# Attention of a transformer layer in one kernel: the written order of all five engines' work is replaced by another order

### What does this kernel compute?

```python
h = layer_norm(x, ln1_g, ln1_b) * (1 + scale1) + shift1      # shift1, scale1 = split(cond @ ada1_w + ada1_b)
q, k, v = heads(h @ wq + bq), heads(h @ wk + bk), heads(h @ wv + bv)   # 16 heads of 32
q, k = rotary(q), rotary(k)
scores = where(mask, q @ k.T / sqrt(32), -inf)
x = x + merge(softmax(scores) @ v) @ wo + bo
h = layer_norm(x, ln2_g, ln2_b) * (1 + scale2) + shift2      # shift2, scale2 = split(cond @ ada2_w + ada2_b)
out = x + gelu(h @ ff_w1 + ff_b1) @ ff_w2 + ff_b2            # ff is 2048
```

### What was edited?

Another order of the same calls.

Every engine does the same operations on the same buffers as before, and the lists name the same calls. Their order is new in `start` and in all four units. With it go the tables that say which of two banks a projection or a transpose takes, and two more waits on TensorE for the conditioning product, whose bank is also one of the second scores' banks. The first scores of the first unit (0, 1, 2) now come directly behind the gathers. The second conditioning product is spread among the first scores. Projections and first scores of the next unit stand in shorter runs: the first two projections of unit 2, `project(2, 0, 0, 1)` and three quarters of `project(2, 0, 1, 1)`, move from unit 1's list into that of unit 0. On VectorE the maxima of the first unit start with two tiles instead of four before `hi_qk(0, 2)`, and `hi_qk(0, 2)` comes before maxima 2 and 3. The diff, with the lists of the later units and of ScalarE, GpSimd and SyncE left out:

```diff
@@ -227,12 +227,12 @@
         z_done, gelu_done, act_hi_done, act_lo_done = sem("z_done"), sem("gelu_done"), sem("act_hi_done"), sem("act_lo_done")
         part_done, tile_done, x1_biased, out_done, stored = sem("part_done"), sem("tile_done"), sem("x1_biased"), sem("out_done"), sem("stored")
 
-        QK_BANK = ((0, 1, 0, 1), (0, 1, 0, 0), (0, 0, 0, 1), (1, 1, 1, 0))
-        V_BANK = ((0, 0, 0, 0), (0, 1, 0, 1), (1, 1, 0, 0), (0, 0, 1, 1))
+        QK_BANK = ((0, 1, 0, 1), (0, 1, 0, 0), (0, 1, 1, 0), (0, 1, 0, 1))
+        V_BANK = ((0, 0, 0, 0), (0, 1, 0, 1), (0, 0, 1, 1), (0, 1, 0, 1))
         WO_BANK = ((1, 0, 1, 0), (1, 0, 1, 0), (0, 1, 0, 1), (0, 1, 0, 0))
-        NORM_BANK = (1, 1, 0, 1)
-        MAX_BANK = ((1, 1), (0, 0), (0, 1), (1, 0))
-        SUM_BANK = ((0, 0), (1, 0), (1, 1), (0, 1))
+        NORM_BANK = (1, 0, 1, 0)
+        MAX_BANK = ((0, 1), (1, 1), (0, 0), (1, 0))
...
@@ -433,6 +433,8 @@
                     i = GRP * s + hh
                     bank, turns = second_bank(u, i)
 
+                    if u == 0 and i == 1:
+                        pe.wait_ge(ada_copied, 2)
                     if turns == 3 and i == GRP * TT + 2:
                         pe.wait_ge(sum_done, TILES * UNITS)
                     elif due(TILES * u + i - 1):
@@ -443,6 +445,8 @@
             def probs_v(u, half, s):
 
                 g, c = s // TT, s % TT
+                if u == s == 0:
+                    pe.wait_ge(ada_sum_done, 2)
                 if s == 0:
                     pe.wait_ge(v_ready, TT * (u + 1))
...
@@ -512,380 +516,397 @@
                 gather(1, 0)
                 gather(0, 1)
                 gather(1, 1)
+                first_scores(0, 0, 0, 1, 2)
                 pe.wait_ge(raw_done, 2)
-                project(0, 0, 3, 0, range(0, 2))
-                first_scores(0, 0, 0, 1, 2)
-                project(0, 0, 3, 0, range(2, 4))
-                conditioned(1, 0)
+                project(0, 0, 3, 0)
                 first_scores(0, 0, 3)
-                conditioned(1, 1)
-                first_scores(0, 0, 4, 5)
                 pe.wait_ge(raw_done, 3)
                 project(1, 1, 0, 0, range(0, 2))
-                first_scores(0, 0, 6)
-                transpose_conditioned(1)
-                project(1, 1, 0, 0, range(2, 4))
+                first_scores(0, 0, 4)
+                conditioned(1, 0)
+                first_scores(0, 0, 5, 6)
+                project(1, 1, 0, 0, range(2, 3))
+                first_scores(0, 0, 7, 8)
+                conditioned(1, 1)
+                first_scores(0, 0, 9, 10)
+                project(1, 1, 0, 0, range(3, 4))
+                first_scores(0, 0, 11, 12, 13)
                 pe.wait_ge(raw_done, 4)
-                project(1, 1, 1, 0, range(0, 3))
-                first_scores(0, 0, 7, 8)
-                project(1, 1, 1, 0, range(3, 4))
-                first_scores(0, 0, 9, 10, 11, 12, 13, 14, 15)
+                project(1, 1, 1, 0, range(0, 1))
+                first_scores(0, 0, 14, 15)
+                project(1, 1, 1, 0, range(1, 4))
                 pe.wait_ge(raw_done, 5)
-                values(1, 1, 0, 0)
+                transpose_max(0, 0, 0)
                 first_scores(0, 0, 16, 17, 18)
                 pe.wait_ge(raw_done, 6)
-                transpose_max(0, 0, 0)
-                pe.wait_ge(v_ready, 5)
                 transpose_sum(0, 0, 0)
-                first_scores(0, 0, 19)
                 pe.wait_ge(max_lo_done, 1)
-                values(1, 1, 1, 0, range(0, 1))
-                first_scores(0, 0, 20)
-                values(1, 1, 1, 0, range(1, 4))
-                pe.wait_ge(recip_t_done, 1)
-                values(1, 1, 2, 0, range(0, 1))
-                first_scores(0, 0, 21)
-                values(1, 1, 2, 0, range(1, 2))
-                first_scores(0, 0, 22)
-                values(1, 1, 2, 0, range(2, 4))
-                first_scores(0, 0, 23)
+                values(1, 1, 0, 0)
+                first_scores(0, 0, 19, 20)
 
             def unit_0():
                 second_scores(0, 0, 0, (0, 1))
-                first_scores(0, 0, 24)
-                second_scores(0, 0, 0, (2, 3))
-                first_scores(0, 0, 25)
+                pe.wait_ge(recip_t_done, 1)
+                values(1, 1, 1, 0, range(0, 2))
+                first_scores(0, 0, 21)
+                second_scores(0, 0, 0, (2,))
+                values(1, 1, 1, 0, range(2, 4))
+                pe.wait_ge(v_ready, 5)
+                values(1, 1, 2, 0, range(0, 2))
+                first_scores(0, 0, 22)
+                transpose_conditioned(1)
+                values(1, 1, 2, 0, range(2, 3))
+                first_scores(0, 0, 23)
+                values(1, 1, 2, 0, range(3, 4))
                 pe.wait_ge(v_ready, 6)
-                values(1, 1, 3, 0, range(0, 3))
-                probs_v(0, 0, 0)
-                values(1, 1, 3, 0, range(3, 4))
+                values(1, 1, 3, 0, range(0, 2))
+                first_scores(0, 0, 24, 25)
+                second_scores(0, 0, 0, (3,))
+                values(1, 1, 3, 0, range(2, 4))
+                pe.wait_ge(v_ready, 7)
+                project(1, 1, 2, 0, range(0, 1))
                 first_scores(0, 0, 26)
-                pe.wait_ge(v_ready, 7)
-                project(1, 1, 2, 0, range(0, 2))
-                first_scores(0, 0, 27, 28)
-                second_scores(0, 0, 1, (0, 1))
+                project(1, 1, 2, 0, range(1, 2))
+                first_scores(0, 0, 27)
+                second_scores(0, 0, 1, (0,))
+                first_scores(0, 0, 28)
+                second_scores(0, 0, 1, (1,))
                 project(1, 1, 2, 0, range(2, 3))
                 first_scores(0, 0, 29)
+                project(1, 1, 2, 0, range(3, 4))
+                second_scores(0, 0, 1, (2, 3))
+                probs_v(0, 0, 0)
+                first_scores(0, 0, 30, 31)
+                second_scores(0, 0, 2, (0, 1))
                 pe.wait_ge(v_ready, 8)
                 transpose_norm(1, 0)
-                second_scores(0, 0, 1, (2,))
-                project(1, 1, 2, 0, range(3, 4))
-                second_scores(0, 0, 1, (3,))
-                first_scores(0, 0, 30, 31)
                 pe.wait_ge(raw_done, 7)
-                project(1, 1, 3, 0, range(0, 2))
+                project(1, 1, 3, 0, range(0, 3))
+                second_scores(0, 0, 2, (2,))
+                project(1, 1, 3, 0, range(3, 4))
+                second_scores(0, 0, 2, (3,))
                 pe.wait_ge(h32_done, 5)
                 transpose_max(0, 0, 1)
-                project(1, 1, 3, 0, range(2, 4))
-                second_scores(0, 0, 2, (0,))
-                first_scores(1, 1, 0)
                 probs_v(0, 0, 1)
-                second_scores(0, 0, 2, (1,))
+                second_scores(0, 0, 3, (0, 1))
+                first_scores(1, 1, 0, 1)
                 pe.wait_ge(raw_done, 8)
-                transpose_sum(0, 0, 1)
+                transpose_norm(1, 1)
+                second_scores(0, 0, 3, (2,))
+                first_scores(1, 1, 2)
+                probs_v(0, 0, 2)
+                second_scores(0, 0, 3, (3,))
+                first_scores(1, 1, 3, 4)
+                second_scores(0, 0, 4, (0, 1))
+                probs_v(0, 0, 3)
+                second_scores(0, 0, 4, (2, 3))
+                first_scores(1, 1, 5, 6)
+                second_scores(0, 0, 5, (0, 1, 2))
                 pe.wait_ge(max_lo_done, 2)
-                transpose_norm(1, 1)
-                second_scores(0, 0, 2, (2,))
-                first_scores(1, 1, 1, 2, 3)
-                second_scores(0, 0, 2, (3,))
-                second_scores(0, 0, 3, (0, 1))
-                probs_v(0, 0, 2)
-                second_scores(0, 0, 3, (2, 3))
-                second_scores(0, 0, 4, (0,))
-                first_scores(1, 1, 4, 5, 6)
-                probs_v(0, 0, 3)
-                second_scores(0, 0, 4, (1, 2))
-                first_scores(1, 1, 7, 8, 9)
-                pe.wait_ge(recip_t_done, 2)
                 transpose_norm(1, 2)
-                second_scores(0, 0, 4, (3,))
-                second_scores(0, 0, 5, (0,))
-                first_scores(1, 1, 10)
-                second_scores(0, 0, 5, (1,))
+                second_scores(0, 0, 5, (3,))
                 probs_v(0, 0, 4)
-                second_scores(0, 0, 5, (2,))
-                first_scores(1, 1, 11)
-                second_scores(0, 0, 5, (3,))
-                first_scores(1, 1, 12, 13)
+                first_scores(1, 1, 7)
                 second_scores(0, 0, 6, (0, 1))
+                first_scores(1, 1, 8)
                 probs_v(0, 0, 5)
-                first_scores(1, 1, 14)
-                second_scores(0, 0, 6, (2,))
+                first_scores(1, 1, 9)
                 pe.wait_ge(h32_done, 6)
                 transpose_norm(1, 3)
-                first_scores(1, 1, 15)
-                second_scores(0, 0, 6, (3,))
```

(245 more changed lines are left out.)

769 lines of the change are left out of this document (335 added, 434 removed).

### Where does the old version spend its time?

How to read it: one execution, slowest core, us unless ns; L and a number is a source line. 1 busy time by engine, 2 the same in 40 slices (tenths; PEclk the granted TensorE clock), 3 DMA queues, 4 the chain that set the end, 5 groups by cost and what they waited for, 6 DMA issues and landing times.

```text
span 449.7 us, 5760 instructions; the slowest of 8 cores (444.3 to 449.7 us)
## 1 busy us (share of the span) xinstructions
PE 413.3 (92%) x1944; PEld 289.8 (64%) x1944; DVE 250.5 (56%) x462; ACT 253.0 (56%) x542; POOL 126.8 (28%) x125
## 2 busy tenths in 40 slices
PE   0879978989898989999998999999999999999996
PEld 0447636643375537576665458888888888888884
DVE  4357778899954667767896977547231131111113
ACT  1264556789976797967977757557444222222220
POOL 3001985377333616151114350003033200000000
PEclk9999977999999888999999999999999999999999
DMA  7977233545004250534129156000000020000002
GB/s 204 284 232 225 69 91 98 120 125 126 3 30 114 53 135 24 117 80 95 23 72 352 65 192 237 0 1 1 1 0 0 1 93 1 0 0 1 0 1 94
DMA packets 21785, 37.81 MB, mean 84 GB/s; under 512 B 3944, under 2 KB 7530, under 8 KB 21308
## 3 DMA queue, kind: packets, MB, share of 16 engines
q1 hardware_dynamic: 18556, 31.15, 25.3%
q10 hardware_dynamic: 3200, 6.29, 4.1%
HBM read 23.24 MB, written 2.17 MB: 56 GB/s over the span
## 4 chain that ended last, share of the span: by engine, by line
PE 67%; DMA 9%; DVE 7%; ACT 6%; POOL 4%; SPq 3%; issue 3%; DVEq 0%; POOLq 0%; ACTq 0%
PE banks L908 19%; PE banks L915 19%; PE banks L348 5%; PE banks L453 5%; PE banks L440 5%; PE banks L372 4%; PE banks L424 4%; ACT banks L1000 3%; DMA mask<-in_mask 3%; PE banks L360 3%; DMA wo<-in_wo 2%; ACT probs L993 2%; DMA x_res<-in_x 2%; DVE neg_max L1387 1%; DMA mask_scratch<-mask 1%
## 5 line engine op out<-in xcount | busy, mean ns | idle before, releaser
L1000 ACT ACTIVATE banks<-banks,neg_max 128x512 f32<-128x512 f32 x128 | 85.8, 675 | 23.9 <-DVE neg_max L1387 23.3
L1387 DVE TENSOR_REDUCE neg_max<-banks 128x1 f32<-128x512 f32 x128 | 83.4, 682 | 20.4 <-PE banks L424 20.0
L1742 DVE TENSOR_TENSOR act_t_lo<-act,act_t_hi 128x512 fp32r<-128x512 f32 x32 | 22.6, 705 | 113.7 <-ACT act_t_hi L1266 113.7
L993 ACT ACTIVATE probs<-banks 128x512 f32<-128x512 f32 x128 | 72.1, 612 | 15.0 <-PE banks L440 14.4
L1258 ACT ACTIVATE act<-banks,vecs 128x512 f32<-128x512 f32 x32 | 22.1, 689 | 96.3 <-PE banks L908 96.3
L424 PE MATMUL banks<-k_stack,q_stack 97*128 97x512 f32 x128 | 53.3, 459 | 6.8 <-ACT banks L1000 6.4
L440 PE MATMUL banks<-q_stack,k_stack 99*128 99x512 f32 x128 | 51.1, 442 | 3.9 <-ACT probs L993 3.2
L908 PE MATMUL banks<-h_t_hi,w_hi 128*128 128x512 f32 x128 | 50.4, 394 | 0.2 <-DVE w_lo L1503 0.2
L908 PE MATMUL banks<-h_t_hi,w_lo 128*128 128x512 f32 x128 | 49.9, 390 | 0.0
L908 PE MATMUL banks<-h_t_lo,w_hi 128*128 128x512 f32 x128 | 49.8, 389 | 0.0
L915 PE MATMUL banks<-w_hi,act_t_lo 128*128 128x512 f32 x128 | 49.8, 389 | 0.0
(11 more groups left out here) (138 smaller groups left out, 733.1 us busy)
## 6 DMA issues: line engine op xcount, KB each, us to landing
ada<-in_ada_w SPq DMA_DIRECT2D x4, 1024.0 KB, 10.9
w<-in_ff_w ACTq DMA_DIRECT2D x4, 1024.0 KB, 8.5
o<-recip_scratch SPq DMA_DIRECT2D x32, 64.0 KB, 2.1
w<-in_ff_w SPq DMA_DIRECT2D x2, 1024.0 KB, 6.7
out<-x_res SPq DMA_DIRECT2D x8, 256.0 KB, 2.1
q_stack<-part_hi SPq DMA_DIRECT2D x28, 64.0 KB, 2.0
k_stack<-part_hi SPq DMA_DIRECT2D x28, 64.0 KB, 2.0
q_stack<-q_stack SPq DMA_DIRECT2D x7, 256.0 KB, 3.0
```

The source lines that it names most:

```text
L993: nc.scalar.activation(probs[:, s % 2, hh, :], second_bank(u, i)[0][:], ACT.Exp).then_inc(exp_done, 1)
L1000: nc.scalar.activation(first[i % 3][:], first[i % 3][:], ACT.Exp, bias=neg_max[:, half, i:i + 1], accum_out=sums[:, half, i:i + 1]).then_i ...
L1387: nc.vector.tensor_reduce(neg_max[:, half, i:i + 1], first[i % 3][:], AX_X, ALU.max, negate=True).then_inc(max_done, 1)
L1742: nc.vector.tensor_tensor(act_t[1][:, j % RING, :], act32[:, j % 2, :], f32(act_t[0][:, j % RING, :]), ALU.subtract).then_inc(act_lo_done, 1)
```

### What were the times without the change?

| | before |
|---|---|
| median of 3 runs | 454.62 us (451.99 to 461.38) |
| the profiled execution's own time | 451.51 us |
| its span, slowest core (all cores) | 449.7 us (444.3 to 449.7) |
| TensorE matmul busy | 413.3 us (92%) |
| VectorE busy | 250.5 us (56%) |
| ScalarE busy | 253.0 us (56%) |
| GpSimd busy | 126.8 us (28%) |
| mean granted clock, slowest core | 0.976 |

### Did it help?

The edit saved 6.2% of the run time.

| | before | after |
|---|---|---|
| median on the device | 453.62 us (4 runs, 451.99 to 461.38) | 425.1 us (4 runs, 423.25 to 426.31) |
| ratio, 95% interval | | 0.938 (0.932 to 0.944) |
| span, slowest core (all cores) | 449.7 us (444.3 to 449.7) | 424.5 us (418.9 to 424.5) |
| TensorE matmul busy | 413.3 us | 395.8 us, with the same 1944 records |
| VectorE, ScalarE busy | 250.5, 253.0 us | 242.4, 251.3 us |

The new order takes 28.5 us off. 450 us was predicted, with a range of 442 to 457 us.

The account below looks back on a forecast made before the run. The prediction took TensorE to bound the kernel, and in attention how well its list hides ScalarE. From 454.6 us it took 5 us of idle time (2.5 first gap, 2.5 short ones), giving 450 us, range 442 to 457.

Parts of the forecast that it names:

- 184.5 of 200 us: TensorE's busy time from 60 to 260 us; only the other 15.5 us and low-clock time were held recoverable.
- A third of the idle time: From 60 to 260 us TensorE idles 15.5 us; about a third, 5 us, was expected back.
- the first gap: TensorE's 2.9 us wait for ScalarE's sums of exponentials at the start of the first scores; 2.5 us expected back.
- many short ones: TensorE's short idle gaps between 60 and 260 us; 2.5 us expected back in all.
- A stretch of low clock like that at 0.61: Around the first gap, 13 us at clock 0.61, costing about 5 us; expected to come again, so no gain counted.
- The tail: The kernel's last part, where TensorE is always busy; expected to keep its length.
- The finer interleaving: Strongest way to slower: more semaphore meetings in the attention, 13 us lost, 467 us; slower by over 2% had chance 0.11.

### Why was the prediction right or wrong?

**The direction and the size.** A kernel of 453.6 us was forecast at 450, in a range of 442 to 457. It took 425.1 us, 0.938 of before. Faster was right, but the measured time lies outside the range, and the sum was 5 us for what is 28.5 us.

**Main cause.** The new order deals TensorE's projections and value products out more finely among the attention scores, so that ScalarE less often waits while TensorE projects, and TensorE less often waits for ScalarE. In the second of the four units the old list has them in 10 runs of up to 24 matmuls, the new list in 23 runs, most of 3 matmuls and none over 9. On a core at full clock in both profiles that unit went from 54 to 44 us, while ScalarE worked 43.6 us in it before and 43.4 us after, and some 4 us of TensorE's work left it for others. ScalarE's named waits in the 56 us from 120 us on fell from 10.8 to 0.9 us. The cause was tested by undoing it: with the pieces of each projection and value product brought together into one run of 12 matmuls on TensorE, and the lists of all other engines left as they are, the kernel took 451.6 us, against 433.5 us for the new order and 454.4 us for the old one on the same chip. That is 18.1 of 20.8 us, but this chip had lowered the clock to 0.81 for a part of both new kernels and not for the old one. On the cores that it spared, the old order took 448.5 us, the new one 421.0 us and the one with whole runs 437.3 us: 16.3 of 27.5 us, some 60%, come back. ScalarE's waits over the first two units rose from 10.2 to 22.9 us. The 60% hold two things that weren't separated: cores with whole runs also had more time at half clock, and the other engines' lists were still those made for the pieces.

**"TensorE is busy for 184.5 of 200 us; the other 15.5 us are idle, and the change can take back only idle time and time at the lower clock."** This step failed. The busy time of matmuls is not TensorE's load. A matmul of 512 columns is shown 0.39 us or more long, and back-to-back ones start 0.23 us apart. A score matmul that stands alone is shown 0.40 to 0.50 us long, so 0.17 to 0.27 us of waiting can hide behind it, and on one core the 256 of them took 94.8 us from start to next start, for 59 us of work. After the change the same 256 take 78.5 us. The page "Perfetto Trace Analysis" of the Trainium skill, section "Identifying the Most-Contended Engine", warns that the busy share of matmuls is no good measure of how near TensorE is to its limit; the trace agrees, as matmul busy time over the whole kernel fell from 413.3 to 395.8 us with the same 1944 records, part of it by the clock. The page gives as the reason that such instructions look smaller in a trace; here they are shown longer (0.39 us) than the distance of their starts (0.23 us), and the measurement decides. A direct test: with 128 more score matmuls (29 us at 0.23 us) the old order grew by 13 us only, to 466.1 us, or by about 18 us if the 5 us that its clock gave back are added (the estimate is below). So at least 11 of the 29 us went into time that the profile mostly shows as busy or as short waits.

**"ScalarE is busy for 160.7 us and VectorE for 156.6 of the 200, so neither has to set the pace over the whole stretch, but each can in a place where the list has no projections."** This was right, and it was the thing to price: around the start of the unit that took 54 us in the old order, ScalarE was busy for 9.4 us in one stretch of 10 us and for 5.1 us in the next but one. A mean of 80% over 200 us was made of full and of half-empty stretches. A bound was at hand, the own work of each engine in each unit: for the unit above it is 43.6 us for ScalarE and, as an estimate from the lists and the starts, about 44 us for TensorE, 10 us below the unit's time.

**"A third of the idle time comes back: 2.5 us of the first gap and 2.5 us of many short ones."** Mis-sized. Between 60 and 260 us the idle time fell from 15.5 to 8.2 us, by 7.3 and not by 5 us, and most of the 28.5 us was not in idle time that the profile shows. The first part wasn't confirmed: closing the 2.9 us gap alone, by taking three maxima ahead of the split of a key part, made the old order 0.5% slower (456.0 us), with 27 us at half clock on the median core instead of 20.

**"A stretch of low clock like that at 0.61 will come again, so nothing is counted."** Wrong on the chip of the result: the profile before has 20.4 us at half clock on the median core, the one after 1.7 us. What that is worth can only be estimated. Before, core 4 had 10.2 us at half clock and took 444.8 us, cores 2 and 7 had 23.9 us and took 448.4 and 448.3 us; 3.5 us for 13.7 us makes some 5 us for 20.4. The larger part is the order itself, as the unit that fell from 54 to 44 us shows, on a core whose clock was full throughout it in both profiles.

**"The tail keeps its length."** Right: 188.0 us before and 187.4 us after, from the last scores to the end.

**"The finer interleaving makes TensorE meet the semaphores more often, which could cost 13 us."** It did not come. The idle time in the five stretches of 40 us fell from 15.5 to 8.2 us and did not grow to 28.5. TensorE's named waits between 62 and 140 us for the sums of exponentials fell from 4.4 to 0.7 us, though 3.6 us of waits without a named releaser came up in their place.

**Where it lies, and what stays open.** With the new order on all engines up to the end of the first unit and the old one behind it the kernel took 449.9 us (ratio 0.992), the other way round 444.1 us (0.979), and both make 0.938. So more of it lies behind the first unit, above all in the second. That unit takes 43.8 us in the new order and 45.0 us where only what precedes it is old, 55.8 us in the old order and 56.7 us where only what precedes it is new, though in this last case TensorE has as little left to do in it as in the new order. The halves sum to 13.5 of 28.5 us. About 6 us of the rest is a block of projections that the second of these two kernels has where its orders meet; the remaining 9 us stay open, and how the clock shares in them wasn't separated. Nor is it shown that the new order has used up TensorE's slack: with the first scores issued twice it grew by 17 us at full clock, about as much as the old order with its clock allowed for; in the second unit alone the repeats cost 6.4 us where they had cost 4.0. The banks' tables weren't tried by themselves.

### What carries over to other kernels?

Don't take matmul busy time as load: count the matmuls and multiply by the distance between the starts of back-to-back ones, and set that beside ScalarE's and VectorE's work, stage by stage, in stretches of 10 us and not of 40. Where one engine is full and another half-empty by turns, dealing the independent matmuls out in pieces of a microsecond can bring the stage down to the work of its fullest engine; with the same pieces in runs of 12 some 60% of the gain was lost. Compare variants at the same clock, core by core if need be. Closing the longest visible gap can be worth nothing.

### What did the runs show of the hardware that was not expected?

On two chips the new order and its variants ran at a granted clock of 0.81 for 159 us, from about 31 us into the span to 190 us, on most cores. It is neither of the two levels 1.2 and 2.4 GHz. Cores with it have a mean clock of 0.92 to 0.93; on the same chips most cores of the old order ran at 0.95 to 0.99. The page "TensorE: Matmul & The Clock Gate" of the Trainium skill, Part 1, section "Seeing it yourself", tells of a third one, a peak-current limit at 13/16 of the clock that comes once three cores of a die run dense matmuls. The level agrees (13/16 is 0.8125). That page has it on the whole die and held while the load lasts. Here, in the new order with its first scores issued twice, two cores of a die had it (mean clock 0.933 and 0.934) beside two that had not (0.999). And in the new order itself it ended at 190 us, while TensorE was busy for 199.2 of the 200 us from 220 to 420 us, at 1.00; where they differ, the measurement decides.

It cost the new order about 10 us: on one chip its 28 cores at a mean clock of 0.92 to 0.93 took 430.8 us in the median, its four without it 421.0 us. 159 us at 0.81 would cost 30 us if TensorE's speed set the pace throughout. That it cost less fits that ScalarE's work bounds these units about as closely as TensorE's, but this wasn't tested. So the gain of one change was 28.5 us on one chip and 20.8 us on another.
